# Silu of the gate branch by tanh, with its product moved into the next chunk's scans

### What is the reference?

```python
xz = hidden_states @ W_in.T
x, z = (xz[..., :D_INNER], xz[..., D_INNER:])   # D_INNER 256, 2 x 1024 tokens
delta = jax.nn.softplus(dt_low @ W_dt.T + b_dt)
...
y = fp_step(y_star)          # ninth evaluation: mix, normalise, scan, layer_norm
z2 = z + _shift1(y) @ W_zy.T
return jax.nn.silu(z2) * y @ W_out.T
...
x = x + ga * attn            # residual, then layer norm and the experts
```

### What does the change do?

Silu(z) = z * (tanh(z/2) + 1) / 2. ScalarE writes tanh(z/2) into `sT`; VectorE forms (tanh + 1) * z, with z read from PSUM, and then multiplies by y; the factor 0.5 goes into the gate. In chunks with a successor, the two VectorE steps stand behind the second scan (tile 1) of the next chunk; before, the one product stood ahead of its first scan. `out_mm` waits for the second step.

```diff
-                    A(sT[:, m, :], yps[:, m, :], ACT.Silu).then_inc(z_silu, 1)
+                    A(sT[:, m, :], yps[:, m, :], ACT.Tanh, scale=0.5).then_inc(z_silu, 1)
...
+            def times_z(c):
+
+                dve.wait_ge(z_silu, c * 2 + 2)
+                V.scalar_tensor_tensor(sT[:, :, :], sT[:, :, :], 1.0, yps[:, :, :], ALU.add, ALU.mult).then_inc(s_ok, 1)
+                dve.wait_ge(s_ok, c * 2 + 1)
+                V.tensor_tensor(sT[:, :, :].rearrange("p k (b t) -> p k b t", b=NB),
+                                sT[:, :, :].rearrange("p k (b t) -> p k b t", b=NB),
+                                yT[:, :, :, 1:T + 1].rearrange("p b k t -> p k b t"), ALU.mult).then_inc(s_ok, 1)
...
             def gate(c):
                 dve.wait_ge(o_mm, c + 1)
                 for b in range(NB):
                     V.tensor_scalar(gated[:, b * T:(b + 1) * T], yps[:, 0, b * T:(b + 1) * T], modT[:, 2, b:b + 1],
-                                    None, ALU.mult).then_inc(o_sc, 1)
+                                    0.5, ALU.mult, ALU.mult).then_inc(o_sc, 1)
...
-                      after=([(3, lambda: gate(c - 1)), (7, lambda: residual(c - 1, True))] if c else []) +
+                      after=([(1, lambda: times_z(c - 1)), (3, lambda: gate(c - 1)), (7, lambda: residual(c - 1, True))] if c else []) +
...
-                dve.wait_ge(z_silu, c * 2 + 2)
-                V.tensor_tensor(sT[:, :, :].rearrange("p k (b t) -> p k b t", b=NB),
-                                sT[:, :, :].rearrange("p k (b t) -> p k b t", b=NB),
-                                yT[:, :, :, 1:T + 1].rearrange("p b k t -> p k b t"), ALU.mult).then_inc(s_ok, 1)
                 if not more:
+                    times_z(c)
                     gate(c)
                     residual(c, True)
...
             def out_mm(c):
-                pe.wait_ge(s_ok, c + 1)
+                pe.wait_ge(s_ok, c * 2 + 2)
```

### What does the profiler show before the change?

The page is one execution under the profiler, slowest core; times in us unless marked ns, Lnnn a source line. Parts: engine busy times, 40 slices in busy tenths (PEclk is TensorE's granted clock), DMA queues, the critical chain, the costliest instruction groups (busy, mean ns, idle before and its releaser), DMA issues.

```text
span 1996.8 us, 46972 instructions
## 1 busy us (share of the span) xinstructions
PE 1707.8 (86%) x14448; PEld 1249.5 (63%) x14448; DVE 1845.8 (92%) x3074; ACT 1582.8 (79%) x4189; POOL 1575.9 (79%) x1286
## 2 busy tenths in 40 slices
PE   5888888888899888988899888988898889978984
PEld 3656665655666666665666666655666666655874
DVE  4899999998999999998899999997999999997665
ACT  5888888878888888878788888878888888864453
POOL 0899989986788888875788888885788888893574
PEclk8999999999999999989899999999999999998997
DMA  2000000000000000000000000000000000005113
GB/s 55 1 1 0 0 0 0 0 0 1 1 0 0 0 0 0 0 1 1 1 0 0 0 0 0 0 1 1 2 0 0 0 0 0 0 15 165 35 51 93
DMA packets 25810, 21.25 MB, mean 11 GB/s; under 512 B 6166, under 2 KB 22316, under 8 KB 25740
## 3 DMA queue, kind: packets, MB, share of 16 engines
q1 hardware_dynamic: 22988, 14.74, 2.5%
q0 software_dynamic: 2752, 5.64, 1.1%
HBM read 15.46 MB, written 4.92 MB: 10 GB/s over the span
## 4 chain that ended last, share of the span: by engine, by line
PE 31%; DVE 14%; ACT 11%; POOL 11%; issue 8%; DVEq 1%; DMA 1%; POOLq 0%; SPq 0%; ACTq 0%
PE ups L1464 12%; POOL gring L401 7%; DVE hring L961 7%; PE yps L1441 5%; PE mm L1404 4%; ACT U L484 4%; DVE hring L971 3%; ACT nrm L560 2%; ACT decay L542 2%; PE mm L1396 2%; POOL y_rows L454 1%; POOL U L447 1%; PE ups L1470 1%; ACT nmr L557 1%; DVE xD L855 1%
## 5 line engine op out<-in xcount | busy, mean ns | idle before, releaser
L401 POOL TENSOR_TENSOR gring<-hring,crep 128x1024 f32<-128x1024 f32 x576 | 1364.3, 2369 | 230.0 <-DVE hring L971 146.7
L484 ACT ACTIVATE U<-v,Bn 128x256 f32<-128x256 f32 x2176 | 896.6, 499 | 0.0
L961 DVE TENSOR_TENSOR_SCAN hring<-decay,hcar,ups 128x512 f32<-128x512 f32 x663 | 793.7, 1259 | 14.1 <-PE ups L1464 14.1
L1464 PE MATMUL ups<-ident,U 128*128 128x128 f32 x4608 | 729.4, 284 | 18.5 <-ACT U L484 7.0
L1464 PEld LDWEIGHTS ups<-ident,U 128*128 128x128 f32 x4608 | 551.7, 150 | 229.2 <-issue 152.3
L971 DVE TENSOR_TENSOR_SCAN hring<-decay,hcar,ups 128x256 f32<-128x256 f32 x978 | 663.2, 729 | 31.2 <-ACT decay L542 15.9
L1441 PE MATMUL yps<-gring,sel 128*32 128x256 f32 x4608 | 371.4, 394 | 117.2 <-POOL gring L401 114.5
L1441 PEld LDWEIGHTS yps<-gring,sel 128*32 128x32 f32 x4608 | 91.3, 108 | 219.9 <-POOL gring L401 176.5
L1404 PE MATMUL mm<-imix,yT 128*128 128x256 f32 x544 | 129.0, 380 | 0.0
L1470 PEld LDWEIGHTS ups<-ident,hcaT 72*128 72x128 f32 x816 | 125.6, 194 | 0.0
L1470 PE MATMUL ups<-ident,hcaT 72*128 (+1 forms) x816 | 116.0, 211 | 0.0
(11 more groups left out here) (256 smaller groups left out, 2082.9 us busy)
## 6 DMA issues: line engine op xcount, KB each, us to landing
decay<-in_We SPq DMA_DIRECT2D x12, 384.0 KB, 7.0
decay<-in_We SPq DMA_DIRECT2D x12, 192.0 KB, 6.8
gring<-y_rows SPq DMA_DIRECT2D x8, 256.0 KB, 5.0
xmid<-in_hidden SPq DMA_DIRECT2D x8, 128.0 KB, 3.3
h_rows<-U SPq DMA_DIRECT2D x4, 256.0 KB, 3.2
out<-xmid SPq DMA_DIRECT2D x8, 128.0 KB, 1.9
U<-h_rows,nx POOLq DMA_INDIRECT x43, 2.8
y_rows<-U,nx POOLq DMA_INDIRECT x43, 2.3
```

Of the source, the lines that this page charges most:

```text
L401: nc.gpsimd.tensor_tensor(gring[:, g % 4, :, :], hring[:, g % 4, :, :], crep[:, b, q:q + 1, :].to_broadcast([128, 4, T]), ALU.mult).then_i ...
L484: last = A(U[:, q, tt, :, 32 * n:32 * n + 32], v[:, b, tt, :].rearrange("p (k d) -> p k d", k=8), ACT.Copy, scale=Bn[:, b, tt, 4 * q + n:4 ...
L961: V.tensor_tensor_scan(hring[:, g % 4, 2 * k:2 * k + 2, :].rearrange("p j t -> p (j t)"), decay[:, tile // 2, b, :, :].rearrange("p j t -> ...
L1464: last = MM(ups[:, bank, at:at + 128], U[:, q, tt, 4 * blk + j, :], ident[:, :], start=True, stop=not state, is_transpose=True, skip_group ...
```

### What were the times without the change?

| | |
|---|---|
| median of 3 runs | 1996.68 us (1995.93 to 1997.08) |
| profiled execution | 1998.6 us, span 1996.8 us |
| VectorE busy | 1845.8 us (92%) |
| TensorE matmul busy | 1707.8 us (86%) |
| ScalarE busy | 1582.8 us (79%) |
| GpSimd busy | 1575.9 us (79%) |
| ScalarE decay exponentials, line 542 | 128, median about 0.7 us |

### What was predicted before the run?

It took the boundary chain through ScalarE's decay exponentials and TensorE's decay banks as the bound: 1996.7 us plus three boundaries at 2.7 (8.1) and 1.2 in the last chunk gave 2006.0. It predicted 2005.5 us, range 2001 to 2009.

### Did it help?

The kernel now needs 0.90% more time.

The changed kernel took 2014.88 us (median of 4 runs, 2012.86 to 2018.71) against 1996.34 us before (median of 4): 18.5 us slower, ratio 1.0090, 95% interval 1.0077 to 1.0104. It is outside the predicted range of 2001 to 2009 us.

The account below looks back on a forecast made before the run.

Parts of the forecast that it names:

- the direction and the path: At chunk boundaries: banks 6 and 7 wait behind out matmuls for the product, ScalarE idles, no slack; slower by over 0.2%, chance 0.84.
- the product's removal from its old place: VectorE at a boundary: moving the 1.22 us product away brings nothing, as VectorE idled there until 483.35 for the decays.
- the table load: ScalarE at a boundary: the load between Silu and Exp, 1.28 us on the chain, goes, since Tanh and Exp share a set.
- the price of the second pass: VectorE behind the second scan: extra 128x1024 pass priced 1.21 us, both passes 2.5 us, ending at 485.95.
- the price of the out matmuls: TensorE behind the product at a boundary: out matmuls take 1.88 us, so bank 6 is transposed by about 488.3.
- The sum: Whole kernel: three boundaries at 2.7 us cost 8.1, the last chunk 1.2; 1996.7 + 9.3 = 2006.0 us.
- The last chunk: End of the last chunk: the extra VectorE pass is exposed and costs 1.2 us.

### Why the time rose by 18.5 us, twice what was predicted

**Main cause.** At each of the three chunk boundaries the product was put behind two scans of the next chunk, while TensorE's out matmuls, which need it, kept their place in TensorE's queue, ahead of decay banks 6 to 15. At each boundary TensorE stood idle 5.75 us for the product, and ScalarE 7.2 to 7.5 us for bank 6. With both VectorE passes put back to the old place and nothing else changed, the kernel took 2001.3 us instead of 2014.9 (before: 1997.2 in the same rounds), and with Silu and a single product, only moved, 2013.5 us. The move makes the loss; tanh against Silu hardly counts.

**Right: the direction and the path.** The prediction said that the banks wait for the product, that ScalarE idles there, that the delay is passed on without slack, and that the product's removal from its old place brings nothing since VectorE idled there anyway (it still idled 1.78 us ahead of its first scan, waiting for a decay). A boundary, from the start of VectorE's last two U products to the next unit's mix, went from 20.8 to 26.4, 26.8 and 26.8 us: 17.7 us, and 40 us later ScalarE's copies still lagged by the full 5.6 us at the first. Letting banks 6 and 7 pass ahead of the out matmuls, with VectorE's work untouched, gave 2009.6 us, each boundary 0.7 to 1.3 us shorter; holding the out matmuls up by 4.4 us more at each boundary with extra matmuls, again with VectorE's work as changed, gave 2021.1 us.

**Right: the table load.** ScalarE's loads at the decays went from four to one, 1.28 us each, and the first scan began 1.46 us earlier. The Trainium skill, ScalarE: Activation LUTs, section Table sets, names tanh as a member of exp's set; the trace agrees, with three loads fewer. This gain was spent within the boundary: with Silu, its load and a single moved product, the product ended 9.19 us after VectorE's last two U products began, and with tanh and two passes the second ended after 9.20.

**Wrong: the price of the second pass.** "2.5 of product" for the two passes was taken from passes of this size that took 1.2 us. The first, with one input in PSUM, did take 1.19. The second, with both inputs in SBUF, took 2.54, since it came while GpSimd's multiplies ran (1.89 us each) and waited for the one under way. With this pass reading PSUM in place of one SBUF operand, it took 1.23 us, GpSimd's four multiplies took 7.45 instead of 8.43, and the kernel 2009.2 us. Before the change, the product came 0.25 us ahead of GpSimd's first multiply: it took 1.22 and GpSimd's multiply waited instead (2.71 us). The Trainium skill, SBUF — State Buffer, section Who interferes with whom, states that a VectorE instruction with two SBUF inputs contends with a GpSimd instruction that reads SBUF, and that the order of issue decides which of the two is held up; these traces agree, with 2.54 us for VectorE's pass in one order and 2.71 us for GpSimd's multiply in the other.

**Wrong: the price of the out matmuls.** "The out matmuls take 1.88" was read off a TensorE that had worked up to that moment. After 5.75 us idle they took 3.78, at a granted clock of 0.50 instead of 1.00, that is 1.2 instead of 2.4 GHz. With six matmuls of no use in the wait the clock stayed at 1.00, they took 1.98, a boundary was 1.9 to 2.3 us shorter and the kernel took 2008.1 us. The Trainium skill, TensorE: Matmul & The Clock Gate, section What's actually happening, has the same two levels, with the lower one for an idle engine; the trace agrees, as the granted clock fell from 1.00 to 0.50 within the wait of 5.75 us.

**The sum.** Predicted per boundary 2.7 us; with 1.3 for the second pass's wait and 1.9 to 2.3 for the clock it is 5.9 to 6.3, measured 5.6 to 6.1. ScalarE got bank 6 at 491.35 us at the first boundary, where the prediction had 488.3. Three boundaries make the loss. (The end of the product, 485.95 in the prediction, is 485.91 by its own terms; measured 486.96.) The step that failed is thus a size, twice: durations were moved to a new place as if they belonged to the instruction, when one belonged to what GpSimd did at that time and the other to what TensorE had done just before.

**The last chunk.** The prediction added 1.2 us for the exposed second pass. The gate came 2.5 us later after VectorE's first pass: 1.26 for the second pass and 1.25 since there, too, the out matmuls were slower (3.33 against 2.08 us from the end of the product to the gate). At GpSimd's first gather 2.0 us of it were left. The expert stage behind it was 1.8 us shorter than in the one profile of the kernel before; it was 1.9 us shorter with Silu and a single moved product, too, so tanh is not what shortens it, and the cause stays open. The passes at their old place left the kernel 4.1 us slower than before, of which, in the profiled execution, the one boundary with slow out matmuls (3.17 us) has 1.7 and the last chunk about 1.8; the rest is not settled.

### What carries over to other kernels?

When a producer is moved behind other work on its own engine, look at the consumer's queue: everything behind the consumer moves too, even what has nothing to do with it. Moving the consumer behind two of the decay banks gave back a part (2009.6 us); moving it further was not tried, and no variant here was faster than the kernel before. A duration from a row holds for its surroundings; at the new place ask which other engine reads SBUF at that time, and how long TensorE will have been idle before its next matmul.

### What did the runs show of the hardware?

- A VectorE multiply of 128x1024 with two SBUF inputs took 1.22 us ahead of GpSimd's multiply and 1.98 to 2.54 us when one was under way; with one input in PSUM it took 1.23 us under the same GpSimd load, and GpSimd's four multiplies together were 1.0 us shorter.
- The four records of out matmuls took 1.88 to 1.99 us with TensorE busy until then or idle for 0.6 to 0.94 us, 1.98 or 3.17 us after 2.05 us of idling, 2.9 to 3.7 us after 2.20 us (last chunk), and 3.4 to 3.8 us after 4.45 to 5.75 us. With 1.67 to 2.13 us of idling behind a few small transposes they took 3.78 us as well, so the last wait alone does not tell.
- A matmul of 128x512 in f32 took two records and 0.87 us at a granted clock of 1.00, where I had reckoned half of it.
